# The sine products of the rotation of Q and K computed on GpSimd instead of VectorE

### What does this kernel compute?

```python
def rotate_half(x):
    x1, x2 = jnp.split(x, 2, axis=-1)
    return jnp.concatenate([-x2, x1], axis=-1)
q, k, v = proj(layernorm(x), Wq, bq), proj(ctx, Wk, bk), proj(ctx, Wv, bv)   # 16 heads of 16
q = q * cos + rotate_half(q) * sin
k = k * cos + rotate_half(k) * sin
attn_w = softmax(einsum('bhqd,bhkd->bhqk', q, k) * scale)
x = x + tanh(g_xattn) * (einsum('bhqk,bhkd->bhqd', attn_w, v) @ Wo + bo)
x = x + tanh(g_ffn) * ffn(layernorm(x))     # top-64 tokens for each of 16 experts
```

### What was edited?

The two sine products of each step move from VectorE's sequence to GpSimd's, between the cosine product and the addition, with the same operands and halves. The semaphore of the cosine product goes away. VectorE's next qk copy now waits for the sine products instead.

```diff
@@ pool, step
                     pool.tensor_tensor(
                         split(rot_a[:, :]), split(qk[:, :]),
                         rope[:, 0, :, :].unsqueeze(2).broadcast_to([P, 2, HEADS, HD]),
-                        ALU.mult).then_inc(s_rot_cos, 1)
-                    pool.wait_ge(s_rot_cos, n + 1)
+                        ALU.mult)
+                    for half in range(2):
+                        a = pool.tensor_tensor(
+                            halves(rot_b)[:, :, :, half, :], halves(qk)[:, :, :, 1 - half, :],
+                            rope[:, 1, :, half * 8:half * 8 + 8].unsqueeze(2).broadcast_to([P, 2, HEADS, 8]),
+                            ALU.mult)
+                    a.then_inc(s_rot_sin, 1)
                     pool.wait_ge(s_rot_sin, n + 1)
                     need(pool, s_qk_hi, n)
                     pool.tensor_tensor(qkr[:, :], rot_a[:, :], rot_b[:, :], ALU.add).then_inc(s_rot, 1)
@@ dve, step
                     dve.wait_ge(s_qk_ps, n + 1)
-                    need(dve, s_rot_cos, n)
+                    need(dve, s_rot_sin, n)
                     dve.scalar_tensor_tensor(out=qk[:, :], in0=qk_bank[:, :], scalar=1.0 / W_UP,
...
-                if has(t + 2):
-                    n = t + 2
-
-                    dve.wait_ge(s_qk_sb, n + 1)
-                    need(dve, s_rot, n)
-                    for half in range(2):
-                        a = dve.tensor_tensor(
-                            halves(rot_b)[:, :, :, half, :], halves(qk)[:, :, :, 1 - half, :],
-                            rope[:, 1, :, half * 8:half * 8 + 8].unsqueeze(2).broadcast_to([P, 2, HEADS, 8]),
-                            ALU.mult)
-                    a.then_inc(s_rot_sin, 1)
```

More of the change, by code:

```diff
@@ L191, in attention_phase @@
         s_v_lo = sem("v_lo")
-        s_rot_cos = sem("rot_cos")
         s_rot_sin = sem("rot_sin")
@@ L367, in rstd, with halves @@
                                    minus_half[:, :], ALU.pow).then_inc(rs, 1)
+            def halves(a):
+                return a[:, :].rearrange("p (c h t j) -> p c h t j", c=2, t=2, j=HD // 2)
             def split(a):
@@ L757, in low @@
                                                 op0=ALU.mult, op1=ALU.subtract)
-            def halves(a):
-                return a[:, :].rearrange("p (c h t j) -> p c h t j", c=2, t=2, j=HD // 2)
             for w in range(4):
```

### What did one profiled run look like?

The page is one execution under the profiler, slowest core; times in us unless marked ns, Lnnn a source line. Parts: engine busy times, 40 slices in busy tenths (PEclk is TensorE's granted clock), DMA queues, the critical chain, the costliest instruction groups (busy, mean ns, idle before and its releaser), DMA issues.

```text
span 3039.8 us, 66604 instructions
## 1 busy us (share of the span) xinstructions
PE 2829.2 (93%) x22632; PEld 1894.5 (62%) x22632; DVE 2036.8 (67%) x4289; ACT 1955.5 (64%) x3946; POOL 1960.0 (64%) x1978
## 2 busy tenths in 40 slices
PE   5888888888859999999999999999999999999998
PEld 4766666666636666666666666666666666666665
DVE  5999999999965555555555555555555555555555
ACT  5998988988855555555555555555555555555553
POOL 4666666666636666666666666666666666666666
PEclk7999999999979999999999999999999999999999
DMA  2111111111115566566665656566565666666564
GB/s 56 43 44 44 43 43 42 45 36 44 38 46 130 123 129 129 123 134 125 129 129 124 130 127 131 124 128 129 124 134 123 129 129 123 132 126 130 126 127 84
DMA packets 251085, 308.26 MB, mean 101 GB/s; under 512 B 19329, under 2 KB 185217, under 8 KB 250753
## 3 DMA queue, kind: packets, MB, share of 16 engines
q1 hardware_dynamic: 177024, 236.87, 25.8%
q0 software_dynamic: 73728, 67.14, 20.2%
HBM read 228.43 MB, written 75.50 MB: 100 GB/s over the span
## 4 chain that ended last, share of the span: by engine, by line
PE 70%; ACT 0%; POOL 0%; issue 0%; DVE 0%; POOLq 0%
PE Y_ps L42 22%; PE G_ps L42 22%; PE V_ps L42 22%; PE X_ps L1140 4%; PE sel_ps L1181 0%; ACT X L1210 0%; POOL out_dram L1345 0%; ACT W L1210 0%; POOL U L1355 0%; DVE Y L1285 0%; DVE pick L1273 0%; POOLq L1344 0%
## 5 line engine op out<-in xcount | busy, mean ns | idle before, releaser
L1355 POOL TENSOR_TENSOR U<-u,U 128x512 f16<-128x512 f32 x512 | 642.8, 1255 | 642.5 <-ACT U L1210 642.5
L1345 POOL DMA_INDIRECT out_dram<-Y,slot_row x512 | 804.7, 1572 | 86.2 <-issue 82.7
L1210 ACT ACTIVATE X<-X_ps 128x512 f16<-128x512 f32 x500 | 298.7, 597 | 821.7 <-PE X_ps L1140 821.7
L1260 DVE SCALAR_TENSOR_TENSOR W<-w_raw,W 128x1024 f16<-128x1024 f32 x384 | 470.5, 1225 | 490.7 <-ACT W L1210 490.7
L42 PE MATMUL Y_ps<-W,U 128*128 128x256 f16 x6144 | 754.1, 273 | 1.8 <-POOL U L1355 1.8
L42 PE MATMUL G_ps<-X,W 128*128 128x512 f16 x3072 | 747.8, 380 | 2.4 <-ACT X L1210 2.4
L42 PE MATMUL V_ps<-X,W 128*128 128x512 f16 x3072 | 748.2, 380 | 0.0
L42 PEld LDWEIGHTS Y_ps<-W,U 128*128 128x128 f16 x6144 | 599.4, 98 | 174.9 <-issue 2.0
L42 PEld LDWEIGHTS V_ps<-X,W 128*128 128x128 f16 x3072 | 300.1, 98 | 364.3 <-issue 1.7
L42 PEld LDWEIGHTS G_ps<-X,W 128*128 128x128 f16 x3072 | 290.0, 97 | 254.9 <-ACT X L1210 2.7
L1313 DVE SCALAR_TENSOR_TENSOR u<-V_ps,sg 128x512 f32<-128x512 f32 x512 | 351.1, 686 | 145.3 <-PE V_ps L42 143.2
(11 more groups left out here) (141 smaller groups left out, 3237.5 us busy)
## 6 DMA issues: line engine op xcount, KB each, us to landing
w_raw<-in_w_dram SPq DMA_DIRECT2D x384, 512.0 KB, 3.7
x_in<-in_x_dram SPq DMA_DIRECT2D x64, 128.0 KB, 2.6
c_in<-in_ctx_dram SPq DMA_DIRECT2D x64, 128.0 KB, 2.0
x_res<-in_x_dram SPq DMA_DIRECT2D x64, 128.0 KB, 2.2
out_dram<-x SPq DMA_DIRECT2D x64, 128.0 KB, 2.1
out_dram<-Y,slot_row POOLq DMA_INDIRECT x512, 3.9
w_raw<-in_Wq_dram SPq DMA_DIRECT2D x1, 256.0 KB, 3.3
w_raw<-in_Wk_dram SPq DMA_DIRECT2D x1, 256.0 KB, 4.0
```

The source lines that it names most:

```text
L1210: return act.activation(out, in_, ACT.Copy, scale=scale)
L1260: return dve.scalar_tensor_tensor(out=out, in0=in_, scalar=scale, in1=hi, op0=ALU.mult, op1=ALU.subtract)
L1345: pool.indirect_dma_start(out=out_rows, out_offset=bass.IndirectOffsetOnAxis(ap=slot_row[:, i % 2, t:t + 1], axis=0), in_=Y[:, t, :], in_o ...
L1355: pool.tensor_tensor(U[:, i % 2, LO, f, :], u32[:, f % 2, :], U[:, i % 2, HI, f, :], ALU.subtract).then_inc(s_u_lo, 1)
```

### How fast was the old version?

| | before |
|---|---|
| time, median of 3 runs | 3042.9 us (3041.19 to 3043.38) |
| profiled execution, its own time | 3041.62 us |
| its span | 3039.8 us |
| busy PE, DVE, ACT, POOL in the whole span | 2829.2, 2036.8, 1955.5, 1960.0 us |
| stretch 400 to 720 us (attention): busy PE | 262.45 of 320 us |
| the same stretch: busy DVE | 303.62 us |
| the same stretch: busy ACT | 284.01 us |
| the same stretch: busy POOL | 208.61 us |

### What happened to the run time?

The kernel now needs 0.59% more time.

The changed kernel takes 3059.96 us (median of 4 runs, 3058.62 to 3064.1), against 3043.04 us of the kernel before in the same comparison: a ratio of 1.0059, 95% interval 1.0042 to 1.0077. It is slower, by about 17 us. The profiled execution took 3058.62 us, its span is 3056.6 us, 16.8 us more than before.

A forecast was written before the change was run, and what follows sets the result against it. Attention was taken as bound by a nearly always busy VectorE and a loop through several engines; 0.17 us more and 0.18 us less per step net about zero over 64 steps, giving 3043 us, range 3027 to 3060 us.

The forecast's parts named there:

- The price of the two products: GpSimd's two sine products of 256 columns in each attention step: 1.38 us for both, taken from additions of 512 columns.
- the length from the qk copy to QS: Attention step, start of VectorE's qk copy to ScalarE's QS: 4.96 us against 4.79 us before, 0.17 us more.
- the copy xT would come earlier: ScalarE's xT copy, which held QS a little longer behind VectorE's rot_b and the transposes, should come earlier; no size given.
- a step would change little: Attention step: 0.17 us more to QS, 0.18 us less waiting of the exponentials for VectorE's minima; net about zero, 64 times.
- one loop of waits: Attention phase: Q/K matmuls, qk copy, GpSimd's rotation, ScalarE's copies and exponentials, next Q/K matmuls; about a whole step, length kept.
- The rival to the slower side: Products in runs of eight columns cost GpSimd about 0.85 us each; 0.3 us more per step, 3062 us; slower outcome 0.35.

### Why the prediction missed

**The main cause.** The change made the kernel slower because TensorE's clock falls to its half level for a part of about half of the attention steps: 31 of 63 steps last 13.24 us on average, at a mean clock of 0.87, where the same steps took 12.50 us before. With TensorE kept busy by extra matmuls in one of its waits and nothing else changed, the clock stayed at 1.00 in 30 of these 31, they took about 12.34 us, and the kernel took 3032.7 us, 27 us less. The same extra matmuls in the kernel before gave only 4.4 us.

**Where the waits come from.** GpSimd now does the cosine product, two sine products and the addition in a row, and ScalarE's QS waits 0.77 us for the result. It doesn't start later than before, counted from the qk copy. But the copy xT, which ScalarE makes just ahead of QS, had begun 1.34 us after the start of the addition and now begins 0.05 us ahead of it. So ScalarE is free early and stands idle. KS and the exponentials of the softmax stand behind QS in ScalarE's sequence. TensorE now waits three times in a row: 0.40 us for an operation that GpSimd does behind the rotation, 0.76 us for VectorE and 0.51 us for the exponentials. These 1.67 us are not more idle time in all: in a step at full clock TensorE is idle for 2.19 us, as against 2.13 us before. They lie closer together, where before a wait of 0.70 us stood alone and the others, of 0.61 and 0.30 us, lay further ahead. That it is the closeness that costs the clock is read from this comparison and wasn't tested apart. With one product given back to VectorE, so that the addition starts 2.21 us after the start of the cosine product and not 2.72 us, TensorE's waits lay as before in most steps, and the kernel took 3024.1 us, faster than before. In the six steps where the row of waits came back, the clock fell in four. How much of the waits belongs to QS and how much to the other operation of GpSimd wasn't separated.

**What was right.** The price of the two products (1.38 us estimated, 1.42 us measured) and the length from the qk copy to QS (4.96 us estimated, 4.80 us measured, 4.79 us before), and that the copy xT would come earlier. That a step would change little was nearly right as long as the clock holds: with the extra matmuls in both kernels the change saves 5.7 us (3032.7 against 3038.4 us), about 0.1 us a step.

**The step that failed.** The forecast followed one loop of waits, from the Q/K matmuls over the rotation and ScalarE back to the next Q/K matmuls, and concluded: "VectorE is relieved, but the loop keeps its length with GpSimd in place of VectorE". That sum held every other duration fixed, TensorE's among them, and so put the clock at nothing without a reason. TensorE's work in the loop then ran in part at half the clock: two groups of transposes took 0.91 and 1.06 us where they had taken 0.65 and 0.61 us, and the next Q/K matmuls came about 1 us behind the end of ScalarE's copy KT of the transposed K, which they had waited for before. The term left out measured 0.74 us in 31 steps, 23 us. The forecast was no change, about 3043 us; 3060 us were measured, at the edge of the range.

**The rival to the slower side** was that the products' runs of eight columns would cost 0.85 us each, which would bring 3062 us. They cost 0.73 us, so this is not why the kernel is slower, and that its time lies so near is chance. The right rival would have been the clock, and the trace of before had its sign: the ordinary steps held a wait of 0.70 us on TensorE, and the six long steps at the end of a routing, with a wait of 2.8 us in addition, ran at a mean clock of 0.80 or 0.89.

**What looked like the cause and was not.** VectorE's normalisation xn grew from 0.39 to about 1.1 us because it stands beside GpSimd's addition. That gave back 64 x 0.7 = 45 us of the busy time that VectorE was freed of. Yet with xn moved to where GpSimd is idle (0.40 us) the kernel took 3059.7 us, no less: TensorE's wait of 0.76 us for VectorE went, and its wait for the exponentials grew from 0.51 to 1.33 us.

### What carries over to other kernels?

When work moves from a full engine to an idle one, follow the chain that passes through it to TensorE, and ask where TensorE will now wait: waits that add up to hardly more than before can cost the clock of the matmuls behind them. Compare the granted clock step by step, not over the span, where 0.981 and 0.969 look alike. And try a part of the move: with one of the two products moved the kernel gained 19 us, where with both it lost 17 us.

### What did the runs show of the hardware?

TensorE's clock showed its two levels within single steps of the changed kernel: 1.00 in 569.00 to 571.40 us, where TensorE was busy for 1.14 of 2.40 us, and then 0.57 in the mean of the next 3.95 us, where it was busy all the time. So the price of the partly idle stretch was paid by the busy work behind it. Steps with the same waits ran through at full clock, as the one of 12.35 us that begins at 593.59 us, with waits of 0.39, 0.76 and 0.51 us; what decides between them isn't settled by these runs. The Trainium skill, "TensorE: Matmul & The Clock Gate", section "What's actually happening", states that the slow state (1.2 GHz) is the default and that activity releases the fast one (2.4 GHz). The trace agrees in so far as extra matmuls without any use for the result kept the clock at 1.00.

A VectorE operation beside a GpSimd operation can be held until that one ends, and the hold counts as busy time. In the changed kernel xn started 0.24 us into the addition and ended 0.15 us after it, 1.18 us in place of 0.39 us; moved to where GpSimd is idle, it took 0.40 us. The sine products on VectorE took 1.60 us for two (before) and 1.27 us for one (the other given to GpSimd), and ended 0.62 and 0.28 us behind GpSimd's cosine product: the hold was paid once for two as for one. The Trainium skill, "SBUF — State Buffer", section "SBUF: two separate sides", states that the two engines share a port pair as an exclusive lock, against VectorE's two-port modes and its operations with two SBUF inputs. The traces agree in so far as both operations ended only behind GpSimd's.
